# Identity products behind the taps and the maxima of the first image

## What was changed

A helper multiplies the identity with itself, `n` times, into the first 128 columns of the first bank of the pair that the steps of the attention use; nothing reads the result, and the first group overwrites it. It is called with 2 behind each of the 36 tap products of the first image, and with 3 behind each of the 16 pairs of products for the maxima of the first group. The products are in float32, of 128 x 128 by 128 x 128. They wait for nothing and signal nothing.

```diff
+            def keep_busy(n):
+
+                for _ in range(n):
+                    pe.matmul(ps_s[:, 0, 0:P], ident[:], ident[:], start=True, stop=True)
+
             def start():
...
                     for k in range(TAPS):
                         tap_product(0, ONE * (i * TAPS + k), i % 2, k)
+                        keep_busy(2)
                         if i == 1 and k == 1:
                             fold_weights()
...
                     a_products(0, ONE * TAP_ENTRIES + 2 * a, 0, a)
+                    keep_busy(3)
                 max_rows(0)
```

## The computation

```python
def tok(x):                       # (4, 64, 64, 64)
    y = relu(batchnorm(einsum('oc,bchw->bohw', conv1_w, x) + conv1_b))
    wdyn = einsum('ok,bkhw->bohw', conv2_w, y) + conv2_b      # nine taps
    return einsum('bckhw,bkhw->bchw', unfold3x3(x), wdyn).reshape(b, h * w, c)

def attn(s):                      # (4, 4096, 64), one head
    q, k, v = s @ Wq.T + bq, s @ Wk.T + bk, s @ Wv.T + bv
    prob = softmax(masked(q @ k.T / 8))
    return masked(prob) @ v @ Wo.T + bo

def ffn(s):                       # 16384 rows, 8 experts, each row to one of them
    idx, prb = argmax(softmax(s @ gate_w + gate_b)), ...
    return (relu(buf @ w1 + b1) @ w2 + b2)[idx, pos] * prb    # within the capacity

h = tok(x)
h = h + attn(layernorm(h))
out = h + ffn(layernorm(h))
```

## Where the time went without the edit

| what | before |
|---|---|
| time, median of 3 runs | 1673.57 us |
| time of the profiled execution | 1674.08 us |
| its span | 1672.3 us |
| mean granted TensorE clock | 0.97 |
| TensorE matmul busy | 1485.2 us (89%) |
| VectorE busy | 1186.4 us (71%) |
| ScalarE busy | 687.6 us (41%) |
| GpSimd busy | 480.5 us (29%) |

### Profiler output for the unedited kernel

The page is one execution under the profiler, slowest core; times in us unless marked ns, Lnnn a source line. Parts: engine busy times, 40 slices in busy tenths (PEclk is TensorE's granted clock), DMA queues, the critical chain, the costliest instruction groups (busy, mean ns, idle before and its releaser), DMA issues. The chain is left out here.

```text
span 1672.3 us, 24384 instructions
## 1 busy us (share of the span) xinstructions
PE 1485.2 (89%) x8815; PEld 715.1 (43%) x8815; DVE 1186.4 (71%) x1906; ACT 687.6 (41%) x828; POOL 480.5 (29%) x447
## 2 busy tenths in 40 slices
PE   4569999999999999998999999999999996089972
PEld 2234444445444444454444444444444443066651
DVE  4867788886887888768878887777556764057762
ACT  1124444444444444444444444444444443044441
POOL 4712222101023343010244420105200000747776
PEclk9999999999999999999999999999999998599996
DMA  8100000200000002000000000000000000245540
GB/s 312 51 1 1 1 1 1 52 1 1 26 7 10 10 11 68 1 1 26 5 7 7 8 11 1 1 26 19 10 1 1 1 1 26 60 109 143 142 109 1
DMA packets 35122, 53.13 MB, mean 32 GB/s; under 512 B 9391, under 2 KB 28360, under 8 KB 33468
## 3 DMA queue, kind: packets, MB, share of 16 engines
q1 hardware_dynamic: 26128, 42.79, 8.7%
q0 software_dynamic: 8640, 8.77, 1.7%
q10 hardware_dynamic: 236, 0.01, 0.0%
HBM read 27.81 MB, written 28.15 MB: 33 GB/s over the span
## 5 line engine op out<-in xcount | busy, mean ns | idle before, releaser
L1030 ACT ACTIVATE p<-ps_sa 128x1024 f32<-128x1024 f32 x512 | 524.4, 1024 | 662.1 <-PE ps_sa L845 659.6
L1296 DVE TENSOR_REDUCE mx<-ps_sa 128x2 f32<-128x1024 f32 x512 | 621.6, 1222 | 242.5 <-PE ps_sa L655 226.7
L764 PE MATMUL ps_o<-p,xn 128*64 128x512 f32 x2048 | 553.2, 619 | 0.5 <-ACT oT L982 0.3
L837 PE MATMUL ps_sa<-q,xT 64*128 64x512 f32 x1024 | 253.0, 490 | 7.8 <-ACT p L1030 6.6
L528 POOL DMA_INDIRECT slots_x<-xw,put_at x128 | 129.4, 1011 | 429.6 <-DVE put_at L1670 237.5
L655 PE MATMUL ps_sa<-xT,q 64*128 64x512 f32 x1024 | 214.6, 415 | 13.9 <-DVE mx L1296 11.1
L837 PEld LDWEIGHTS ps_sa<-q,xT 64*128 64x128 f32 x1024 | 95.9, 184 | 278.7 <-ACT p L1030 246.3
L845 PE MATMUL ps_sa<-q,xT 64*128 64x512 f32 x1024 | 206.5, 399 | 0.0
L839 PE MATMUL ps_sa<-q,xT 64*128 64x512 f32 x1024 | 203.4, 393 | 0.0
L764 PEld LDWEIGHTS ps_o<-p,xn 128*64 128x64 f32 x2048 | 101.7, 135 | 184.7 <-issue 175.6
L603 POOL DMA_INDIRECT out<-p,add_at x142 | 143.1, 1007 | 62.4 <-issue 39.0
(11 more groups left out here) (229 smaller groups left out, 1288.4 us busy)
## 6 DMA issues: line engine op xcount, KB each, us to landing
slots_x<-h SPq DMA_DIRECT2D x16, 650.0 KB, 8.5
h<-in_experts SPq DMA_DIRECT2D x72, 130.0 KB
xm<-slots_x SPq DMA_DIRECT2D x72, 130.0 KB
xh<-in_x SPq DMA_DIRECT2D x8, 528.0 KB, 6.1
xc<-in_x SPq DMA_DIRECT2D x8, 512.0 KB, 8.1
out<-h SPq DMA_DIRECT2D x4, 1024.0 KB, 3.8
out<-p,add_at POOLq DMA_INDIRECT x142
slots_x<-xw,put_at POOLq DMA_INDIRECT x128, 2.2
```

Source lines behind the costliest of these rows:

```text
L764: mm = pe.matmul(ps_o[D * i:D * (i + 1), :], xn[:, t // G % 2, 2 * j + i, :], p32[:, j % R32, i * 512:(i + 1) * 512], start=(j == 0), stop ...
L837: pe.matmul(ps_s[:, 2 * (j % SB) + half, :], xT[rows, x, 0, keys], q1[rows, t % 3, :], start=True, stop=False)
L1030: act.activation(p32[:, j % R32, :], ps_s[:, 2 * (j % SB):2 * (j % SB) + 2, :], ACT.Exp, scale=SCALE).then_inc(p_ready, 1)
L1296: dve.tensor_reduce(mx[:, a % QT, 2 * (a // QT):2 * (a // QT) + 2], a_pair(base + p), AX.X, ALU.max).then_inc(a_used, 2)
```

## On the chip

About level: a run takes 0.27% more time than it did.

The kernel takes 1678.74 us, the median of 9 runs (1672.0 to 1681.65), beside 1673.57 us before on the same chip. The ratio is 1.0027, with a 95% interval of 1.0016 to 1.0038: slower by 0.27% (the two medians alone lie 0.31% apart). The profiled execution took 1681.15 us, its span is 1679.3 us, and its mean granted clock is 0.954.

A forecast was written before the change was run, and what follows sets the result against it. The prediction took VectorE to set the pace until the first group and TensorE to bound the rest. It summed +3 us of delay and -4 us of gain to -1 us, giving 1672.5 us, range 1666.5 to 1680.

The forecast's parts named there:

- a first group that starts at the higher clock: First group's steps after the maxima: filling beforehand would let them start at the higher clock, the forecast's source of gain.
- That VectorE set the pace before the change: Until the first group at 107.62 us: VectorE frees each tap's place and reduces 16 pairs, 1.22 us each; TensorE waits.
- three products behind a pair exceed its 1.22 us at the lower clock: Maxima: a pair with three identity products takes 1.7 us of TensorE at the lower clock, over VectorE's 1.22.
- That they stay under it at the higher clock: Maxima: a pair with three identity products takes 0.9 us at the higher clock, under VectorE's 1.22.
- The price of 0.43 us for a product at the lower clock: Each float32 identity product over 128 columns: about 0.43 us at the lower clock, estimated from the L629 row, half at the higher.
- the pair's own share: Maxima: the pair's own products, without filling, take 0.43 us at the lower clock or 0.22 at the higher.
- until the clock rises; I put that at 3 us: First and last nine taps and head of each run of maxima: filling delays VectorE at the lower clock, +3 us.
- The gain was put at 4 us: First group's first two steps 1.5 + 0.7 = 2.2 us, plus about 1.8 from the maxima's spreading, queries and transposes.
- The delay forecast for the first and last nine taps: Taps: filling at the lower clock delays VectorE there, as part of the 3 us.
- the forecast 0.9 and 0.45: Taps: two identity products behind a tap take 0.9 us at the lower clock or 0.45 at the higher; idle there 0.39.
- The way out that was named as the strongest one: Clock stays low between runs: 36 taps and 16 maxima delayed some 0.2 us each, nothing back, about 1682 us.

## Review

### Why the prediction was wrong

The measured outcome is a loss, 1678.74 beside 1673.57 us, with a ratio of 1.0027; the forecast was 1672.5 us, most likely within 0.2% of before. It added 3 us, by which the identity products would delay VectorE until the clock rises, and took off 4 us for a first group that starts at the higher clock. The range up to 1680 us holds the time, but the side was wrong.

The main cause: TensorE's clock fell back to its lower level among the 16 pairs for the maxima, for the last twelve of them in the profiled run of the change, and at that level a pair with three identity products takes 2.30 us of TensorE, while VectorE reduces a pair in 1.22 us, one every 1.14. So VectorE, which set the pace before, waits for TensorE behind the filling: its idle time ahead of the reductions rose from 5.5 to 14.2 us, and the stretch from the first tap to the spreading of the maxima grew from 84.5 to 93.6 us, by 9.1. What follows is bound by TensorE and passes that on; 2.2 us came back in the first group (1310.0 to 1307.8 us from the spreading to the last counts). With 0.2 us from the earlier first tap and 0.3 at the end, that is the profiled run's 9.1 - 2.2 - 0.2 + 0.3 = 7.0 us. With the products at the maxima alone the kernel took 1680.19 us beside 1672.91, and that stretch 95.8 us; with them at the taps alone the stretch was as long as before (84.3 us); with one product instead of three behind each pair it was 86.3. With three products like a tap's behind each pair, in an execution in which the clock rose at about 81 us and stayed high, a pair took 1.33 us and the stretch 85.0. That the other runs of the change follow the profiled one is read from their times and mean clocks; no trace of them was kept.

Point by point:

- That VectorE set the pace before the change, and that three products behind a pair exceed its 1.22 us at the lower clock, was right. That they stay under it at the higher clock was not. The forecast had 1.7 us for a pair with three products at the lower clock, and 0.9 at the higher; measured are 2.30 and 1.30. The price of 0.43 us for a product at the lower clock, taken from a float32 product on 64 rows, held for each product beyond the first: from one behind a pair to three, a pair grew from 1.45 to 2.30 us. What was too small is the pair's own share, 0.72 instead of 0.43 us, and the first product behind it, again about 0.72. Why these two take longer wasn't found.
- The step that failed is the delay "until the clock rises; I put that at 3 us". It took for granted, in the sum, that a filled TensorE brings the higher clock soon and keeps it, so that the filling delays VectorE only in some of the taps and at the head of each run of maxima. In the profiled run TensorE was busy for 13.00 of 13.00 us from 86 us on and for 15.14 of the next 16.50, and the granted clock read 0.50 throughout. The term was 9.1 us, not 3. The Trainium skill, in "TensorE: Matmul & The Clock Gate", Part 1: The HAM clock gate, has the same rule as that step, that the default is the slow clock and activity releases it. The trace agrees with it in the taps, where the records fall from 0.77 to 0.48 us within the first five products, and disagrees in the maxima; there the measurement decides.
- The gain was put at 4 us, 2.2 from the first two steps of the first group and 1.8 from the maxima's spreading, the queries and the transposes, and came to 2.2. The first group did not start at the higher clock: the spreading took 1.04 us and the first step 3.64, both as before. Only the second (2.12 instead of 2.79) and the fourth step (2.14 instead of 3.71) were quicker. The fourth was not in the sum, so that it is luck that the steps gave just 2.2 us. When the clock was high from the third pair of the maxima on, with three products like a tap's in place of the identity products, the same part was 3.5 us shorter; that is near the forecast 4, but 1.6 of it is again the fourth step.
- The delay forecast for the first and last nine taps didn't come: the filled taps end where they did, and the transposes behind them begin at 75.83 us instead of 75.80. Two products behind a tap took 0.71 us at the lower clock and 0.36 at the higher, less than the forecast 0.9 and 0.45, and the tap products became quicker (578 ns instead of 805). That VectorE does other work between the taps may have hidden the rest; this wasn't tested by itself.
- The way out that was named as the strongest one, that the clock stays low and the time comes to about 1682 us, is close to what happened in the slower runs, but by luck in the number: it had 36 taps and 16 maxima lose some 0.2 us each, which is 10.4 us and would give 1684, while the taps lost nothing, a pair at the lower clock took up to 1.16 us more than VectorE's 1.14, and 2.2 us came back. Its weight was misjudged: by the times it is not the exception but the usual case. Of the nine runs of the change two were near 1672 us, with a mean granted clock of 0.963 and 0.964; the two slowest, at 1681 us, had 0.954. As an estimate, 0.010 of 1,675 us at half the clock is about 33 us at the lower level, about as long as the stretch at 0.50 in the profiled run (86 to 120 us). The five runs with products like a tap's behind the pairs show the same split: 0.965 and 1672.08 us in the one whose trace has the higher clock there, 0.953 to 0.957 and 1679.42 us or more in the others. That the quick runs held the higher clock is thus likely, but no trace of such a run of the change itself was taken.

What stays open: why the clock rises in some runs of the maxima and not in others; and why the kernel with the taps' products alone is 1.0019 (1.0008 to 1.0029) of before, with its extra time not in the taps but, in the one profiled run, in the experts' stage (258.5 beside 255.7 us). In the profiled run of the change that stage took 256.0 us; how much of it the other runs of the change lose there is not known.

### What to carry to other kernels

Filling the gaps of an engine that waits is free only if the filling, priced at the engine's lower clock, still ends before the engine it feeds needs the next piece: here one product behind a pair (1.45 us) lengthened the stretch by 1.8 us and three (2.30 us) by 9.1, against a reduction of 1.22 us, while two behind a tap left it as long as before. Price the filling together with the work it stands between, from start to start of the rows: the first product behind a pair took 0.72 us, each further one 0.43, and the pair itself 0.72. A gain that hangs on a clock's rise should be judged over many runs and beside each run's granted clock, since one kernel showed both outcomes, 1672 and 1682 us, and its profile only one of them.

### What the runs showed of the hardware that was not expected

- TensorE stayed at a granted clock of 0.50 for about 30 us while it was busy for 28.1 of 29.5 us (86 to 115.5 us), with small float32 products and pairs on half the rows; yet with two such products behind each tap the tap products went from 0.77 to 0.48 us at 24.7 us, after the first three, while without them the 36 tap products took 0.81 us on average.
- Three identity products of 128 columns in float32 and three products of 512 columns like a tap's make a pair take equally long, 2.30 us from start to start at the lower clock, and 1.30 and 1.33 us at the higher.
- In the trace of the kernel before, the granted clock reads 1.00 from the start to 116 us, while products there run at the pace that goes with 0.50 in the other traces (0.79 us for a pair). In the trace after it reads 1.00 up to 34 us, while tap products took 0.77 us at 22.27 and 23.55. Up to the first change of the clock that these traces show, the durations are to be trusted and the column is not; and a mean over the span takes the error in (two runs of the kernel before took 1673.05 us each, one at 0.969, the other at 0.946).
